# Low parts of the expert weights, gate parts and the bias sum moved to later units of the first slot

**Trace summary.** How to read it: one execution, slowest core, us unless ns; L and a number is a source line. 1 busy time by engine, 2 the same in 40 slices (tenths; PEclk the granted TensorE clock), 3 DMA queues, 4 the chain that set the end, 5 groups by cost and what they waited for, 6 DMA issues and landing times.

```text
span 512.5 us, 13556 instructions
## 1 busy us (share of the span) xinstructions
PE 486.8 (95%) x5019; PEld 377.0 (74%) x5019; DVE 433.5 (85%) x1222; ACT 421.5 (82%) x787; POOL 211.2 (41%) x496
## 2 busy tenths in 40 slices
PE   7978988997999999999999999999998999999997
PEld 6867956775777777777877777777776788676775
DVE  5877789897997898898988899789879887888776
ACT  1585898896887889788888888889988988799994
POOL 7007730884078704882088506880388210000000
PEclk9889999999999999999999999999999999999999
DMA  7922212000200020100100020002000000000000
GB/s 200 308 78 80 63 31 47 3 22 12 48 22 22 8 53 1 43 3 17 42 22 22 12 48 22 22 3 59 1 22 1 12 2 22 1 3 1 22 3 21
DMA packets 32733, 18.24 MB, mean 36 GB/s; under 512 B 9884, under 2 KB 30748, under 8 KB 32668
## 3 DMA queue, kind: packets, MB, share of 16 engines
q1 hardware_dynamic: 32224, 17.19, 12.5%
q10 hardware_dynamic: 444, 0.20, 0.1%
HBM read 12.27 MB, written 5.12 MB: 34 GB/s over the span
## 4 chain that ended last, share of the span: by engine, by line
PE 69%; DVE 22%; issue 5%; ACT 4%; DMA 1%; DVEq 0%
PE bank L1559 25%; PE bank L1576 24%; DVE hp L1191 6%; DVE x_all L1168 2%; ACT hp L674 2%; DVE rk L1074 2%; PE bank L1473 2%; PE bank L1466 1%; PE bank L1480 1%; ACT w1f L670 1%; PE bank L1460 1%; PE bank L1318 1%; PE bank L1387 1%; PE bank L1444 1%; PE bank L1436 1%
## 5 line engine op out<-in xcount | busy, mean ns | idle before, releaser
L1559 PEld LDWEIGHTS bank<-w2p,hp 128*128 128x128 f16 x3072 | 190.4, 98 | 75.6 <-issue 13.5
L1559 PE MATMUL bank<-w2p,hp 128*128 128x128 f16 x3072 | 212.5, 219 | 10.5 <-DVE x_all L1168 8.3
L1191 DVE TENSOR_TENSOR hp<-w1f,hp 128x512 f16<-128x512 f32 x256 | 178.6, 698 | 44.4 <-ACT hp L674 41.7
L670 ACT ACTIVATE w1f<-bank,b1s 128x512 f32<-128x512 f32 x256 | 176.8, 690 | 47.1 <-PE bank L1576 35.7
L1576 PE MATMUL bank<-xp,w1p 128*128 128x512 f16 x768 | 207.6, 379 | 1.5 <-ACT hp L674 1.3
L674 ACT ACTIVATE hp<-bank,b1s 128x512 f16<-128x512 f32 x256 | 176.0, 688 | 0.0
L491 POOL TENSOR_TENSOR Yb<-Yb,Yt 128x120 f32<-128x120 f32 (+14 forms) x210 | 87.8, 418 | 16.4
L1576 PEld LDWEIGHTS bank<-xp,w1p 128*128 128x128 f16 x768 | 66.6, 98 | 37.8 <-ACT hp L674 3.8
L489 POOL TENSOR_TENSOR Yt<-Zb,Yb 128x120 f32<-128x120 f32 (+14 forms) x210 | 85.2, 406 | 16.5
L1168 DVE SCALAR_TENSOR_TENSOR x_all<-bank,gates,x_all 128x128 f32<-128x128 f32 x256 | 86.9, 342 | 1.1 <-PE bank L1559 0.7
L463 POOL TENSOR_TENSOR x_all<-Qs,x_all 128x512 f32<-128x512 f32 x6 | 8.5, 1422 | 127.2 <-ACT x_all L540 127.2
(11 more groups left out here) (233 smaller groups left out, 557.3 us busy)
## 6 DMA issues: line engine op xcount, KB each, us to landing
Zb<-lt_blocks SPq DMA_DIRECT2D x7, 512.0 KB, 4.5
x_all<-in_L_attn_out_dram SPq DMA_DIRECT2D x4, 512.0 KB, 6.2
w1f<-in_L_ffn_W_dram SPq DMA_DIRECT2D x1, 2048.0 KB, 13.0
w2f<-in_L_ffn_W_dram SPq DMA_DIRECT2D x8, 256.0 KB, 6.8
rk_rows<-rk SPq DMA_DIRECT2D x8, 256.0 KB, 2.3
out_dram<-x_all SPq DMA_DIRECT2D x7, 256.0 KB, 2.3
wkt<-rk_rows SPq DMA_DIRECT2D x6, 256.0 KB, 2.7
lt_blocks<-LT SPq DMA_DIRECT2D x28, 16.0 KB, 1.5
```

Of the source, the lines that this page charges most:

```text
L670: act.activation(hf[u % 2], bank[UP[u % 2]][:, :], ACT.Relu, bias=b1s[:, e, c:c + 1], scale=H_SCALE).then_inc(m["hf"], 1)
L1191: dve.tensor_tensor(hp[e % 2][:, 1, c, :], hf[u % 2], hp[e % 2][:, 0, c, :], ALU.subtract).then_inc(m["hlo"], 1)
L1559: ins = pe.matmul(dn(n, h, e, i), hp[e % 2][:, a, c, i * P:(i + 1) * P], w2p[:, w, e, c, :], start=(c == 0 and j == 0), stop=(c == FB - 1 ...
```

**Old kernel.**

| what | value |
|---|---|
| median of three executions | 513.8 us (513.56 to 515.47) |
| the profiled execution: its own time, and its span | 514.25 us, 512.5 us |
| busy over the span: TensorE, VectorE, ScalarE | 486.8, 433.5, 421.5 us |
| mean granted clock | 0.993 |
| first slot: first `hp` of VectorE, and the last, of unit 31 | 70.27 us, 131.82 us |
| six operations of the gate parts (stages 27, 28) in unit 8: first start, start of the next operation | 87.26 us, 88.16 us |
| ScalarE idle ahead of units 3, 10 and 11 | 0.23, 0.46, 0.84 us |

**Reference program.**

```python
x = L0_attn_out                                   # (8, 512, 128) float32
x = x + attn(layernorm(x), W_write, W_read, ...)  # gated delta rule, chunks, triangular solve
x = x + ffn(layernorm(x), Wr, br, W1, b1, W2, b2)

def ffn(x, Wr, br, W1, b1, W2, b2):               # 8 experts, hidden width 512
    probs = softmax(x @ Wr + br)
    # experts whose cumulated, sorted probability is under 0.8 stay, the first always
    gate = probs * keep
    h = relu(einsum('bth,ehf->betf', x, W1) + b1[None, :, None, :])
    y = einsum('betf,efh->beth', h, W2) + b2[None, :, None, :]
    return einsum('bte,beth->bth', gate, y)
```

**Modification.** In the first slot the low halves of W1 for experts 2 to 7 stand behind units 5, 10, 14, 18, 21 and 25, two or three units before the `up` that reads them; those of W2 stand two or three units before their `down`. Stages 27 and 28 (gate parts) move from unit 8 to 13 and 14, stages 22 and 24 (their transpose and the product with the bias b2) from 11 and 13 to 16 and 18, and stage 26 (the sum with that product) from unit 16 to 20. `BIASED` says ahead of which expert's `gather` the sum stands, now expert 3 in the first slot.

```diff
-        ROUTER_FIRST = {0: (7,), 1: (8,), 2: (9,), 3: (10, 11), 4: (12, 13), 5: (14, 15), 6: (16, 17), 7: (18, 19), 8: (20, 21, 27, 28),
-                        11: (22,), 13: (24,), 16: (26,)}
+        ROUTER_FIRST = {0: (7,), 1: (8,), 2: (9,), 3: (10, 11), 4: (12, 13), 5: (14, 15), 6: (16, 17), 7: (18, 19), 8: (20, 21), 13: (27,), 14: (28,),
+                        16: (22,), 18: (24,), 20: (26,)}
...
-        BIASED = lambda n, h: 2
+        BIASED = lambda n, h: 2 if n or h else 3
...
-        LOW_1 = {1: 2, 5: 3, 10: 4, 14: 5, 18: 6, 22: 7}
-        LOW_2 = {0: 0, 3: 1, 4: 2, 8: 3, 12: 4, 16: 5, 20: 6, 24: 7}
+        LOW_1 = {5: 2, 10: 3, 14: 4, 18: 5, 21: 6, 25: 7}
+        LOW_2 = {2: 0, 7: 1, 11: 2, 15: 3, 19: 4, 23: 5, 27: 6, 30: 7}
```

**Estimate beforehand.** It took VectorE as the bound to about unit 11, then TensorE with VectorE close behind; -1.5 + 0.9 + 0.7 + 0.6 = +0.7 us, carried to the end, gave 514.5 us, range 512.2 to 516.5.

**After the run.** Slower: a run takes 0.72% more time than it did.

The changed kernel took 517.1 us (median of 7 executions, 516.88 to 518.64) against 513.85 us (median of 7, 512.5 to 515.47) for the kernel before: ratio 1.0072, 95% interval 1.0053 to 1.0090. It is slower by 3.25 us.

What follows compares the result with a forecast made beforehand.

Steps and rivals of the forecast that it cites:

- The bound where the change acts: First slot alone: VectorE bounds to about unit 11, ScalarE hardly freer; TensorE full from unit 12 to 25, VectorE close behind.
- An early gain of 1.5 us: Ahead of unit 9's low part VectorE sheds 3.1 us; ScalarE's idle time lets only about 1.5 us through.
- A wait of 0.9 us at unit 16: Up product of unit 16 waits some 0.9 us for its low half, placed behind unit 14's low part.
- The same wait was expected at unit 12: Unit 12 meets the same wait as unit 16; no size of its own was given.
- 0.7 us more at unit 25: The 2.70 us gather wait grows 0.7 us: four low halves and the bias sum between units 18 and 23, before three halves.
- 0.6 us at unit 28: The low half at unit 27 stands ahead of the operation TensorE awaits for 0.77 us: another 0.6 us.
- The low half at unit 30 "may cost a little": The low half at unit 30 may cost a little at the slot's end; no size given.

**Why the prediction was wrong.**

The main cause of the 3.25 us is the place of single low halves of the weights in VectorE's order. Each takes 0.73 to 0.93 us, and four of them (at units 16, 21, 28 and 30) were put where TensorE waits for them, or for an operation one to three places behind them, while VectorE idled 1.4 to 2 us in each of three other places of the slot (the longest without the low clock that fell into it). With only the halves late the kernel took 2.2 us more at a mean clock of 0.999 or above (515.0 against 512.81 us); with only the gate parts, bias product and bias sum late it took 512.75 to 512.89 us at full clock, against 512.64 to 512.88 before. With both late it took 2.9 us more at equal clock, so some 0.7 us shows only where the two come together. With three of the fourteen halves put two to five units earlier again, and all else of the change kept, it took 514.51 us against 514.26, level with the kernel before (ratio 1.0011, interval 0.9994 to 1.0028). The cause is not those three alone: put late in the kernel before (and a fourth by one unit, to keep the order), they cost only 1.4 us at equal clock, as the moves also shortened other waits.

The prediction was a sum of four terms, +0.7 us, for 514.5 us and a range up to 516.5. Step by step:

- **The bound where the change acts: right.** VectorE and ScalarE were both full up to unit 11, TensorE from there on, and nothing but the first slot changed (what follows took 380.6 us in both kernels).
- **An early gain of 1.5 us, from ScalarE's idle time ahead of units 3, 10 and 11: this step failed.** By unit 15 TensorE was only 0.52 us ahead, and 0.45 of that was two small TensorE products (gate transpose and bias product) that had merely moved behind it, as they came back with units 17 and 19. The idle time counted as gain was in part TensorE's doing: ScalarE waited 0.46 us for the up product of unit 10, and TensorE was late there since it had waited 1.45 us at unit 9 for VectorE. The kernel before, TensorE at unit 9 and ScalarE at units 10 and 11:

```profile
84.96 0.83 PE L1559 MATMUL bank<-w2p,hp 128*128 128x128 f16 x12 [1.45 <-DVE hp L1191]
...
87.69 0.69 ACT L670 ACTIVATE w1f<-bank,b1s 128x512 f32<-128x512 f32 x1 [0.46 <-PE bank L1576]
...
89.80 0.69 ACT L670 ACTIVATE w1f<-bank,b1s 128x512 f32<-128x512 f32 x1 [0.84 <-DVE hp L1191]
```

In the changed kernel TensorE waited 1.29 us at the same unit, now for the low half of W2 that had been moved to stand two units ahead of it. And the up product of unit 12 began only as its low half ended (88.91 us, and 87.96 + 0.90 = 88.86). Rows of ScalarE in the changed kernel, units 10 and 12, show 1.09 us of idle time still there, of 1.53 before:

```profile
85.98 0.69 ACT L670 ACTIVATE w1f<-bank,b1s 128x512 f32<-128x512 f32 x1 [0.49 <-PE bank L1576]
...
89.77 0.69 ACT L670 ACTIVATE w1f<-bank,b1s 128x512 f32<-128x512 f32 x1 [0.60 <-PE bank L1576]
```

- **A wait of 0.9 us at unit 16, since two units of lead are none: right.** It was 1.06 us. In the sum it was meant to take back part of a gain that was not there. The same wait was expected at unit 12, where the up product started only 0.19 us later behind the product ahead of it than before.
- **0.7 us more at unit 25: half of it came, and in another place.** The wait there shrank from 2.70 to 2.41 us; the load of that stretch showed at unit 21 first, where TensorE now waits 0.54 us for a gather that stands behind a low half, and the start of unit 22 lost 0.65 us. Together +0.35 us.
- **0.6 us at unit 28: right.** The wait grew by 0.66 us, from 0.77 to 1.43, and with the low half ahead of it put three units earlier it was 0.77 again.
- **The low half at unit 30 "may cost a little", and was left out of the sum: this step failed too, by its size.** It stood ahead of an attention operation (intraT) and cost 0.68 us: TensorE waited 0.74 us for it.

Summed as measured without clock: -0.52 + 1.23 (unit 16) + 0.46 (the two moved products) + 0.64 (units 19 to 25) - 0.29 (wait at unit 25) + 0.66 + 0.68 = 2.86 us. Of the 2.2 us between this and the forecast's +0.7, 1.4 are the early gain (-0.52 and the +0.46 that belongs to it, in place of -1.5) and 0.7 the last half; unit 16 (1.23 for 0.9) and the stretch up to unit 25 (0.35 for 0.7) cancel.

Low clock of TensorE added 1.42 us in the slot of the changed kernel's profiled execution, but it doesn't make the difference between the kernels: the kernel before has low clock in most executions as well, and at a mean clock of 0.990 the two differ by 2.9 us (518.33 us, median of three, against 515.41, median of five). Whether the changed order makes the low clock behind unit 25 more frequent is open. None of its seven executions had a mean clock over 0.997, where 11 of 49 of the kernel before had 0.999 or more; that fits, and is too few to show it.

**What to carry to other kernels.**

In an engine's fixed order a piece of work can cost about its own length where the next thing behind it is awaited by the bounding engine (0.66 to 1.23 us here, for pieces of 0.75 to 0.87), and next to nothing where the engine idles anyway; so the place within a few units decides, not the sum of the work. "As late as its reader allows" is a bad place when the reader's engine runs ahead of the maker by that same lead: here two units. A gain read off another engine's idle time should be checked for who caused that idle time, since it may be the very engine that the change makes wait.

**What the runs showed of the hardware.**

The granted clock fell to 0.50 behind the wait at unit 25 in three of seven profiled executions, for 1.42 to 1.66 us of loss each, and the wait's length did not decide it: behind waits of 2.41, 2.43 and 3.32 us it fell, behind 1.93, 1.96, 2.50 and 2.70 us it stayed at 1.00. By the Trainium skill, "TensorE: Matmul & The Clock Gate", section "What's actually happening", the clock has an idle state of 1.2 GHz and a busy one of 2.4 GHz, set by how busy the engine has recently been. The traces agree with the two levels (0.50 and 1.00 in whole windows). The runs also show that one and the same order, as in the kernel before, is run at full clock throughout in some executions (512.58 to 513.02 us) and at a lower mean clock, with up to 4.6 us more, in others (517.45 us at 0.987).

An operation of VectorE took twice its usual time where one of GpSimd ran beside it. The first low part of the slot took 1.44 us in one trace, started at 69.32 us while GpSimd ran an operation from 69.18 to 70.21 us, and moved the slot by 0.59 us; in the other six traces GpSimd's operation had ended at least 0.7 us before, and it took 0.69 us. The low half of W1 ahead of it lay beside an operation of GpSimd in all seven, and took 1.04 to 1.46 us; low halves of the same size took 0.74 or 0.75 us up to unit 8, while GpSimd was idle. No run moved GpSimd's work, so the cause is read from the overlap and not shown.
